# Expert weights of each pass by SyncE's transfers into seven buffers, the pass tables computed ahead of the index, casts of the hidden products shared by two engines

### What does this kernel compute?

```python
def bitnet_linear(x, W, b):      # ternary weights, activations rounded to 8 bits by one maximum over the tensor
    w_scale = max(mean(abs(W)), 1e-5);  qW = sign(W) * (abs(W) > 0.5 * w_scale)
    i_scale = max(max(abs(x)), 1e-8) / 127;  qx = clip(round(x / i_scale), -128, 127)
    return qx @ qW.T * (w_scale * i_scale) + b

# block 1: attention over ctx, then two linear layers
vis = bitnet_linear(ctx, W_d2v);  img = bitnet_linear(vis, W_img);  fused = bitnet_linear(layernorm(x), W_txt)
for Wa in (W_att0, W_att1):
    kv = bitnet_linear(img, Wa);  k = concat(kv, kv)
    fused += 0.1 * softmax(fused @ k.T / sqrt(128)) @ k
h = relu(bitnet_linear(concat(fused, mean(img)), W_f1))          # 512 wide
x = x + bitnet_linear(h, W_f2)
# block 2: top-1 routing of 8192 tokens to 8 experts
e = route(layernorm(x))          # softmax, best expert, 1280 tokens per expert at most, the others go to expert 0
x = x + (relu(t @ W1[e] + b1[e]) @ W2[e] + b2[e])                # t: layernorm(x)
```

### What was edited?

Every pass's W1, b1 and b2 stand side by side in one table (`w1b`, 512 + 4 + 128 columns per expert); SyncE loads the expert of each pass into a register and starts a transfer from that table into one of seven buffers `w_now`, as soon as the result of seven passes before has been biased. VectorE's copies of W1 and b1 and its load of the expert are gone; it loads the slot of the next pass only. The tables are computed with partition = pass instead of column = pass, before VectorE waits for the products of the one-hots, and one product with `ones` spreads them to all partitions. The loops of the hidden products are written out; every eighth cast is VectorE's. The memsets of `hrun` go to GpSimd before the attention; the first quantisation of the hidden values is cut in four. `keep_busy` adds products whose result nobody reads at five places, and `fill` puts some into the first three attention steps.

```diff
+AHEAD = 7
+WP = FF + NC + E
...
-        w1s = keys[:, 0:NX * FF].rearrange("p (e f) -> p e f", e=NX)
-        w2s = keys[:, NX * FF:2 * NX * FF].rearrange("p (e c d) -> p e c d", e=NX, c=NC)
-        b2bc = keys[:, 2 * NX * FF:2 * NX * FF + NX * E]
+        w1b = keys[:, 0:NX * WP].rearrange("p (e f) -> p e f", e=NX)
+        w2s = keys[:, NX * WP:NX * WP + NX * FF].rearrange("p (e c d) -> p e c d", e=NX, c=NC)
...
-        w1_now = [feat[:, n * FF:(n + 1) * FF] for n in range(DEPTH)]
-        b1_now = [sb(f"b1_now{n}", [P, NC]) for n in range(DEPTH)]
+        w_now = [feat[:, n * WP:(n + 1) * WP] for n in range(AHEAD)]
...
+        pieces = [(i, pair) for i in range(G) for pair in range(2)]
+        def by_vector(k):
+            return k % 8 == 7
...
             sp.wait_ge(s_rows, 16 * (B // SC))
+            sp.wait_ge(s_moe, 16 * 10)
+            sp.wait_ge(s_idx, 2)
+            for a in range(PASSES):
+                e = sp.value_load(expert_of[0:1, a:a + 1], min_val=0, max_val=NX - 1)
+                wait(sp, s_yt, a - (AHEAD - 1))
+                sp.dma_start(w_now[a % AHEAD], w1b[:, bass.ds(e, 1), :].rearrange("p e f -> p (e f)")
+                             ).then_inc(s_wd[a % AHEAD], 16)
...
+            pool.wait_ge(s_fs, 3 * NP)
+            for v in hrun:
+                pool.memset(v, -32768.0).then_inc(s_hrm, 1)
...
+            for k, (i, pair) in enumerate(pieces):
+                if not by_vector(k):
+                    act.wait_ge(s_h, k + 1)
+                    first = 4 * (i % 2) + 2 * pair
+                    act.copy(hint[pair][:, i, :, :], psum[:, first:first + 2, :]).then_inc(s_hcp, 1)
...
+            def keep_busy(n, columns):
+                for _ in range(n):
+                    pe.matmul(columns, f1T[:, 0, 0:P], f1T[:, 0, 0:columns.shape[-1]], start=True, stop=True)
...
             spread_max(Q_X)
+            keep_busy(4, bank(3))
...
+            pe.wait_ge(s_trc, NQ + 2 + 1)
+            keep_busy(4, bank(0))
...
+            def fill(n):
+                keep_busy(n, bank(6))
...
             def step(t, n, last):
+                if last < GR - 1:
+                    fill(3)
                 if last < G:
                     scores(0, t, n, t + 1)
...
+                if 1 <= last < GR - 1:
+                    fill(3)
                 if 1 <= last < G + 1:
                     turn(0, t - 1, n + 1)
...
+                if last < GR - 1:
+                    fill(2)
                 if last < G - 1:
                     project(t + 1)
                     keys_product(0, t + 1)
+                if 1 <= last < GR - 1:
+                    fill(2)
...
             project(0)
+            fill(3)
             attention_steps(lambda a, b, body: for_loop(pe, a, b, body), step)
+            keep_busy(5, bank(0))
             spread_max(Q_CAT)
+            keep_busy(10, bank(0))
...
             spread_max(Q_H)
+            keep_busy(17, bank(0))
...
+            pe.wait_ge(s_tab, 1)
+            pe.matmul(bank(6, 4 * PASSES), ones[:, :], by_pass.rearrange("p k a -> p (k a)"), start=True, stop=True
+                      ).then_inc(s_tab_mm, 1)
...
             def layer1(a):
                 pe.wait_ge(s_gc, a + 1)
+                pe.wait_ge(s_wd[a % AHEAD], 16 * (a // AHEAD + 1))
...
-            global_scale(Q_CAT, [F1], (None, lambda: [dve.memset(v, -32768.0).then_inc(s_hrm, 1) for v in hrun]))
+            global_scale(Q_CAT, [F1])
...
+            for k, (i, pair) in enumerate(pieces):
+                if by_vector(k):
+                    dve.wait_ge(s_h, k + 1)
+                    first = 4 * (i % 2) + 2 * pair
+                    dve.tensor_copy(hint[pair][:, i, :, :], psum[:, first:first + 2, :]).then_inc(s_hcd, 1)
+                wait_cast(dve, k)
+                dve.wait_ge(s_hrm, k + 1)
+                dve.tensor_tensor(hrun[pair], hrun[pair], hint[pair][:, i, :, :], ALU.max).then_inc(s_hrm, 1)
             dve.wait_ge(s_hrm, 2 * G + 2)
-            ch.link(dve.tensor_reduce(part[:, 0, 0:2], hrun[0], AX, ALU.max))
-            do(dve.tensor_reduce(part[:, 0, 2:4], hrun[1], AX, ALU.max))
+            both = feat[:, 0:2 * GT].bitcast(I16).rearrange("p (c n) -> p c n", c=NC)
+            do(dve.tensor_tensor(both[:, :, 0:GT // 2], both[:, :, 0:GT // 2], both[:, :, GT // 2:GT], ALU.max))
+            do(dve.tensor_reduce(part[:, 0, 0:NC], both[:, :, 0:GT // 2], AX, ALU.max))
...
             def quantise_hidden(h):
-                dve.wait_ge(s_relu, (h + 1) * NC)
                 wait(dve, s_f2, 2 * h - 2)
-                dve.tensor_scalar(hq[h % 2], u[h % 2], MAGIC, MAGIC, ALU.add, ALU.subtract).then_inc(s_hq, 1)
+                for c in range(0, NC, 1 if h == 0 else NC):
+                    cs = slice(c, c + 1 if h == 0 else NC)
+                    dve.wait_ge(s_relu, h * NC + cs.stop)
+                    m = dve.tensor_scalar(hq[h % 2][:, cs, :], u[h % 2][:, cs, :], MAGIC, MAGIC, ALU.add, ALU.subtract)
+                m.then_inc(s_hq, 1)
...
+            ch.link(dve.tensor_copy(w1b[:, :, FF:FF + NC], b1col))
...
-            def tables():
+            first, start, end = spans[:, 0, :], spans[:, 1, :], spans[:, 2, :]
...
+            do(dve.tensor_scalar(passed[:, :], upto[:, 0:NX - 1], part_no[:, :], None, ALU.is_le, ALU.add,
+                                 accum_out=of_pass[:, 0:1]))
...
+            dve.tensor_tensor(by_pass, ident[:, 0:PASSES].unsqueeze(1).to_broadcast([P, 4, PASSES]),
+                              of_pass[:, 0:4].unsqueeze(2).to_broadcast([P, 4, PASSES]), ALU.mult).then_inc(s_tab, 1)
             dve.wait_ge(s_inv_mm, B // HT)
...
-            tables()
+            spread = bank(6, 4 * PASSES).rearrange("p (k a) -> p k a", a=PASSES)
+            dve.wait_ge(s_tab_mm, 1)
+            dve.tensor_copy(expert_of[:, :], spread[0:1, 0, :])
+            dve.tensor_copy(slot_of[:, :], spread[0:1, 1, :]).then_inc(s_idx, 1)
...
             def prepare(a):
...
-                wait(dve, s_l1, a - (DEPTH - 1))
-                dve.tensor_copy(w1_now[m], w1s[:, bass.ds(e, 1), :].rearrange("p e f -> p (e f)"))
-                wait(dve, s_hc, a - (DEPTH - 1))
-                dve.tensor_copy(b1_now[m][:, :], b1col[:, bass.ds(e, 1), :].rearrange("p e c -> p (e c)"))
+                wait(dve, s_gt, a - (DEPTH - 1))
                 dve.wait_ge(s_g[t % TURNS], 16 * (t // TURNS + 1))
...
-            for a in range(4):
-                look_up(a)
+            look_up(0)
             for a in range(3):
                 prepare(a)
+                look_up(a + 1)
+                if a == 0:
+                    masks()
```

More of the change, by code:

```diff
@@ L363, in xattn_moe @@
         s_inv_mm = sem("one_hots_used")
+        s_tab = sem("values_of_passes_ready")
+        s_tab_mm = sem("values_of_passes_spread")
         s_idx = sem("indices_ready")
@@ L376, in xattn_moe @@
         s_yt = sem("layer2_biased")
-        s_passed = sem("gpsimd_waits_passed")
-        s_passed2 = sem("vector_waits_passed")
-        s_passed3 = sem("tensor_waits_passed")
+        s_wd = [sem(f"expert_loaded{n}") for n in range(AHEAD)]
         s_dve = sem("vector_chain")
@@ L417, in hidden_steps, with vector_casts, wait_cast @@
                 step(t, t % 2, t)
+        pieces = [(i, pair) for i in range(G) for pair in range(2)]
+        def by_vector(k):
+            return k % 8 == 7
+        def vector_casts(k):
+            return sum(by_vector(j) for j in range(k + 1))
+        def wait_cast(eng, k):
+            if by_vector(k):
+                eng.wait_ge(s_hcd, vector_casts(k))
+            else:
+                eng.wait_ge(s_hcp, k + 1 - vector_casts(k))
         block = stack.enter_context(nc.Block())
@@ L971, in hidden @@
                                  start=False, stop=True)
[L973 to L977, removed]
-                for pair in range(2):
-                    pe.wait_ge(s_hcp, i * 2 + (pair + 1))
-                    hidden(i, 2 * pair, 4 * n + 2 * pair)
-                    hidden(i, 2 * pair + 1, 4 * n + 2 * pair + 1).then_inc(s_h, 1)
-            with pe.Fori(0, G // 2) as r:
-                for n in range(2):
-                    hidden_chunks(r * 2 + n, n, r)
+            for k, (i, pair) in enumerate(pieces):
+                if i % 2 == 0 and pair == 0:
+                    pe.wait_ge(s_catq, i // 2 + 2)
+                if k >= 4:
+                    wait_cast(pe, k - 4)
+                first = 4 * (i % 2) + 2 * pair
+                hidden(i, 2 * pair, first)
+                hidden(i, 2 * pair + 1, first + 1).then_inc(s_h, 1)
             spread_max(Q_H)
+            keep_busy(17, bank(0))
             def out_product(i):
@@ new lines, in _ @@
+            first, start, end = spans[:, 0, :], spans[:, 1, :], spans[:, 2, :]
+            lowest, highest, upto = n8[1][:, :], n8[2][:, :], n8[0][:, :]
+            ch.link(dve.tensor_copy(start[:, 1:NX], ends[:, 0:NX - 1]))
+            ch.link(dve.tensor_copy(end, ends))
+            ch.join()
```

(3 more changed lines are left out.)

108 lines of the change are left out of this document (41 added, 67 removed).

### Where does the old version spend its time?

One profiled execution on the slowest core, in us unless ns is written; L12 is line 12 of the kernel. 1 busy time (PEld: TensorE's weight loads), 2 busy tenths in 40 slices (PEclk: granted clock), 3 DMA queues, 4 the chain that ended last, 5 costly groups with the idle time before them and its releaser, 6 DMA issues.

```text
span 581.6 us, 10698 instructions
## 1 busy us (share of the span) xinstructions
PE 385.9 (66%) x2774; PEld 313.3 (54%) x2791; DVE 402.7 (69%) x1082; ACT 362.7 (62%) x831; POOL 198.0 (34%) x274
## 2 busy tenths in 40 slices
PE   0461436999999579357863321508888898888884
PEld 0320124899998434145632220407878777777874
DVE  2998994388888697669888887865555555554552
ACT  1689986577877199599934520605666665666652
POOL 7300361235445000000000000075077777777543
PEclk9999997599999779769995555766999999999999
DMA  9910000000000000002359300012011111211100
GB/s 202 267 30 0 1 0 0 2 2 1 0 0 0 1 1 0 0 0 61 88 103 270 101 0 0 1 38 47 2 50 53 53 51 52 56 52 52 36 29 33
DMA packets 34015, 25.22 MB, mean 43 GB/s; under 512 B 9096, under 2 KB 30640, under 8 KB 33968
## 3 DMA queue, kind: packets, MB, share of 16 engines
q1 hardware_dynamic: 28608, 15.17, 11.3%
q0 software_dynamic: 4096, 8.46, 5.3%
q10 hardware_dynamic: 1264, 1.03, 0.7%
HBM read 16.20 MB, written 8.45 MB: 42 GB/s over the span
## 4 chain that ended last, share of the span: by engine, by line
DVE 33%; PE 22%; issue 13%; ACT 12%; DVEq 11%; POOL 5%; DMA 3%; SPq 0%; another core or an unknown queue 0%; POOLq 0%; ACTq 0%
PE psum L912 6%; DVEq L1637 5%; PE psum L928 5%; DVE big L1486 4%; DVE feat L1382 4%; POOL out L561 3%; DVE xqT L1655 3%; DVEq L1636 3%; POOL xall L554 2%; ACT tok_b L727 2%; DMA keys<-in_ctx 2%; PE psum L920 2%; DVE feat L1645 2%; ACT big L629 2%; DVE part L1267 2%
## 5 line engine op out<-in xcount | busy, mean ns | idle before, releaser
L554 POOL DMA_INDIRECT xall<-token_rows,src_of x64 | 64.2, 1003 | 202.9 <-DVE src_of L1626 183.7
L796 ACT ACTIVATE xqT<-psum,b_now 128x128 f32<-128x128 f32 x284 | 81.0, 368 | 45.4 <-PE psum L1083 45.4
L561 POOL DMA_INDIRECT out<-xall,src_of x64 | 63.3, 990 | 50.9 <-DVE xall L1660 33.2
L1092 PE MATMUL psum<-keys,xqT 128*128 x568 | 80.1, 284 | 0.0
L1083 PE MATMUL psum<-xqT,feat 128*128 128x128 f32 x568 | 77.7, 281 | 0.0
L1083 PEld LDWEIGHTS psum<-xqT,feat 128*128 128x128 f32 x568 | 71.1, 196 | 0.0
L1092 PEld LDWEIGHTS psum<-keys,xqT 128*128 128x128 f32 x568 | 68.7, 191 | 3.5
L1655 DVE TENSOR_TENSOR xqT<-psum,keys 128x128 f32<-128x128 f32 x71 | 20.7, 292 | 69.9 <-issue 61.8
L1077 PE MATMUL psum<-ident,xqT 128*128 128x128 f32 x71 | 23.9, 336 | 35.7 <-DVE xqT L1649 31.4
L528 POOL TENSOR_TENSOR qb<-qb,arec 128x308 f32<-128x308 f32 x32 | 21.8, 700 | 72.0 <-DVE arec L1325 72.0
L784 ACT COPY xqT<-psum 128x128 f32<-128x128 f32 x71 | 18.9, 267 | 39.8 <-PE psum L1077 39.4
(11 more groups left out here) (297 smaller groups left out, 950.3 us busy)
## 6 DMA issues: line engine op xcount, KB each, us to landing
token_rows<-xall SPq DMA_DIRECT2D x4, 1040.0 KB, 8.0
xall<-in_x SPq DMA_DIRECT2D x8, 512.0 KB, 7.1
keys<-in_L_ffn_W SPq DMA_DIRECT2D x1, 2048.0 KB, 13.5
keys<-in_L_ffn_W SPq DMA_DIRECT2D x8, 256.0 KB, 6.8
keys<-in_ctx SPq DMA_DIRECT2D x4, 462.0 KB, 7.0
xall<-token_rows,src_of POOLq DMA_INDIRECT x64, 2.6
out<-xall,src_of POOLq DMA_INDIRECT x64, 2.3
big<-in_L_xattn_W_f ACTq DMA_DIRECT2D x1, 512.0 KB, 7.8
```

What stands on the lines that cost most here:

```text
L554: pool.indirect_dma_start(xring[:, t % RING, :], None, rows, bass.IndirectOffsetOnAxis(ap=src_of[:, t:t + 1], axis=0)).then_inc(s_g[t % TU ...
L561: pool.indirect_dma_start(out_rows, bass.IndirectOffsetOnAxis(ap=src_of[:, t:t + 1], axis=0), yring[:, t % RING, :], None).then_inc(s_o[t ...
L796: m = act.activation(hT[a % DEPTH][:, P * c:P * c + P], bank(2 + a % 2)[:, P * c:P * c + P], ACT.Relu, bias=b1_now[a % DEPTH][:, c:c + 1])
L1092: m = pe.matmul(bank(4 + a % 2, E), hT[a % DEPTH][:, P * c:P * c + P], w2s[:, bass.ds(e, 1), c, :].rearrange("p e d -> p (e d)"), start=(c ...
```

### What were the times without the change?

| | us |
|---|---|
| median of 3 runs | 583.29 (582.8 to 584.12) |
| the profiled execution | 583.77 |
| its span, first to last instruction | 581.6 |
| PE busy | 385.9 |
| DVE busy | 402.7 |
| ACT busy | 362.7 |
| POOL busy | 198.0 |

### What was predicted before the run?

VectorE's instructions and loads were taken to carry the end, with TensorE and GpSimd close and GpSimd bounding after the first scatter. Gains 25.1 + 4 + 4 + 1 - 0.2 = 33.9 off 583.77 gave 550 us, range 541 to 567.

### Faster or slower?

New time over old: 0.9509, so faster.

The changed kernel takes 553.36 us (median; 551.12 to 555.82), the kernel before 583.04 in the same group (580.34 to 584.12): ratio 0.9509, 95% interval 0.9468 to 0.9549. Forecast were 550 and 541 to 567. The profiled execution took 551.12 us with a span of 549.3, so against the profiled execution before it gains 32.65 us, the forecast 33.9.

The account below looks back on a forecast made before the run.

Parts of the forecast that it names:

- attention's start: First attention steps: added products keep TensorE's clock up; from -6 to +6 us, taken as 4 gained.
- from there to the first relu: Between attention and hidden products: memsets off VectorE, fills, casts moved, one reduction fewer; 0 to 6 us, taken as 4.
- first quantisation, copy of b1: Hidden values quantised in four pieces gain 0 to 1.7 us, taken as 1; b1's copy beside the exponentials costs 0.2.
- expert stage: From the index to the end: earlier start, faster passes, then GpSimd as bound; 25.1 us gained, 22.4 to 27.8.
- Tables and loads: Before the first pass: tables ahead of the index, fewer loads; first layer 1 at 387.5 instead of 396.25, gain 8.7 us.
- Copies gone: First pass to first scatter: VectorE falls to 1.55 us a pass, TensorE's 1.92 paces; 21.9 us instead of 25.4.
- GpSimd the bound: From first scatter to last gather: GpSimd's ordered gathers and scatters pace, 91 steps of 1.27 us, 115.6 us.
- rival 3: Expert passes: GpSimd gains most, 1.24 us a step, and fills give their 6; 545 us, at best 541; chance 0.08.
- Transfers: Expert passes: SP's weight transfers, 182 GB/s with gathers and scatters, keep DMA engines half busy and hide behind passes.
- Rival 2: Expert passes: transfers crowd the 16 DMA engines, deciding from 168 GB/s; 595 us; chance 0.07 beyond 583.
- rival 1: Attention's start: fills do not pay, the clock falls as before; 562 us, at worst 567; chance 0.22.
- The written-out loops: Hidden products: loops written out add code, -1.5 to +1.5 us, taken as 0.

Follow-up runs that it names:

- the two runs with a larger lag: Changed kernel with scatters 22 gathers behind instead of 17: 544.1 us; with 24, tables behind the index and no GpSimd memsets: 541.58 us.
- the first group: Runs sharing one chip: kernel before (583.25 us), changed kernel again (552.43), without fills (559.52), copies back on VectorE (570.78), new tables behind the index (554.54).
- the repeated profile: Profiled execution of the changed kernel run again with nothing altered: 554.7 us; that run's median was 552.43 us, ratio 0.9491.

### Why was the prediction right, step by step?

By profiled executions, in us:

| step | forecast | measured | from |
|---|---|---|---|
| attention's start | 4 | 4.8 | sixth scores 126.07 to 121.23 |
| from there to the first relu | 4 | 3.0 | first relu 245.96 to 238.08, less 4.8 |
| first quantisation, copy of b1 | 0.8 | 0.2 | end of the one-hots 376.03 to 367.98, less 7.9 |
| expert stage | 25.1 | 24.2 | span 581.6 to 549.3, less 8.1 |

*Tables and loads.* The 20 instructions took 3.48 us (forecast 4.0), first layer 1 came 12.0 behind the one-hots instead of 20.2: 8.2 of the 8.7. The reason given was mainly the place, and that part failed: of the 8.2 the place is worth 1.0 (13.0 to 12.0) and the form of the tables 3.1 (16.1 to 13.0), both together some 5 us of time; the remaining 4.1 (20.2 to 16.1) are put down to the loads and copies ahead of the first pass by subtraction alone.

*Copies gone.* TensorE's 1.90 a pass set the way to the first scatter: 20.4 us (21.9 forecast, 25.4 before). Undoing it costs 18.4 us, since 2.5 a pass runs through all 71 and not only to the first scatter.

*GpSimd the bound.* Shown by the two runs with a larger lag and, against it, by the kernel before with the same lag. 1.287 a step, not 1.27: 117.1 for 115.6. The copies gone did not change it (before, 91 steps took 117.4), so rival 3's 1.24 was wrong. The tail is as forecast, 31.7 for 31.5. That the 1.5 us too many of the way to the first scatter and the 1.5 too few here cancel is luck.

*Transfers.* By estimate one weighs on the DMA engines with (0.53 - 0.20) x 2.57 = 0.85 us; no idle time of TensorE ahead of layer 1 has a transfer behind it. 183 GB/s was forecast as 182. Rival 2's 168 GB/s as the limit is refuted by 355.

*Attention.* The clock held, and rival 1 fell: the fills give 7.1 us. That the net is 4.8 and not more comes from a step costed wrongly: "The memsets on GpSimd lie before its first norm, at nothing" holds for GpSimd, but VectorE's quantisation beside them took 1.4 us longer, and the first scores came 1.0 to 1.15 later.

*Between attention and hidden products.* The memsets off VectorE gave 1.6 between maximum and `inv` (3.11 to 1.50, or to 1.77 in some of the runs; forecast 1.4), casts and reduction 0.9 from there to the first relu (the forecast's terms, 1 - 0.9 + 0.5, make 0.6). The fills there, forecast at 2.8 against up to 2 lost, gave nothing that a run shows: ScalarE's scaling covers the first products, and it lasts 5.77 us (the same in the kernel before), not the 2 of the forecast. The other 0.5 of the 3.0 lie between the sixth scores and the maximum. The first quantisation did win 1.7 at the first product of the second layer (253.14 to 243.59, against 7.9 at the first relu) and lost it again at once, ScalarE's relus being the bound there.

*Sum.* The undoings are worth 7.1 (fills), 18.4 (copies) and 5.3 (tables, from another chip): 30.8, against 30.8 between the medians of the first group (583.25 to 552.43). That they meet so exactly is luck: the loads ahead of the first pass, the casts and the memsets (a gain behind the attention, a loss ahead of it) are in none of the three, and parts that share waits need not add up. The written-out loops, taken at 0, were not undone by any run. The profiled execution was the fastest of its four; the median gains 29.7, and the late last gather seen in the repeated profile is one way to lose 3 us, seen in one execution.

### What carries over to other kernels?

When the engine that paces a stage is relieved, work out at once the next one's floor (here 128 instructions of GpSimd x 1.28 us) and ask whether its order lets it reach that floor: one constant was worth some 8 us more, and nothing before. A transfer between SBUF addresses by an idle queue replaces copies on a full engine if the DMA engines have the room; here the share was 0.53, and at 0.98, with every transfer made twice, the kernel lost some 5 us. Price an instruction moved to another engine by what runs beside it there, and fill pauses where an end waits for the clock, not where another engine covers them.

### What did the runs show of the hardware?

- A memset on GpSimd stretches VectorE's instructions beside it: 0.75 to 1.51 us for a scaling of 128x1024, 2.27 to 2.92 for three quantisations. The Trainium skill (SBUF — State Buffer, Who interferes with whom) says that GpSimd and VectorE's two-port modes share a pair of ports, which one holds for a whole instruction while the other is blocked; the trace agrees in that VectorE's four instructions beside the two memsets take 1.4 us longer in all; which engine held the ports when, it does not show. For GpSimd's DMA instructions no such effect shows: 1.290 a step with VectorE's copies (before), 1.287 without.
- A clock that had fallen stayed down under load: TensorE was busy for 15.8 of 16 us at 0.50, the lower level (100 to 116 us, fills ahead of the first step only).
- A transfer of 330 KB between SBUF addresses weighs by estimate 0.85 us on the 16 DMA engines, and 355 GB/s leave GpSimd its pace of gathers and scatters (1.287 a step), though the gathers land later (4.31 instead of 3.14 us to the normalisation).
